# Four graph layers in one kernel: the order in which SyncE's queue loads and stores, and a tiny matmul in place of a sequencer wait ahead of the aggregations

## The chip, the cores and the metric

One core of a Trainium2 chip runs the whole program. The metric is the device time in microseconds; three runs of the kernel before gave 3080.77 us in the median (3079.28 to 3084.82).

## The reference

The input is 128 graphs of 64 nodes with 384 features, and a 64x64 adjacency matrix for each graph. Four blocks follow each other; each normalizes its input, applies ReLU, and adds its result to its input:

```
h = max(layernorm(x), 0); x = x + L0(h, adj)     # two graph layers
h = max(layernorm(x), 0); x = x + L1(h, adj, adj)   # attention, 12 heads
h = max(layernorm(x), 0); x = x + L2(h, adj)     # attention, 12 heads
h = max(layernorm(x), 0); x = x + L3(h, adj)     # two graph layers
```

L0, each of two layers: two projections of h give scores against h, `exp(u) * adj` divided by its row sum is the attention, and `relu(norm(attention @ (h W + b)))` the new h. L1 and L2: q, k, v, scores plus a bias made of adj, softmax, times v, output projection. L3, each of two layers: scores `h h^T`, softmax times adj, three projections of h for the part above, on and below the diagonal, the sum normalized, ReLU. All is float32.

## The kernel before

**Tiling.** Two times 64 nodes fill the 128 partitions, and two such rows are one group of 256 tokens (4 graphs): 32 groups. Two streams, 0 and 1, share them: group 2i + s belongs to stream s in round i, with i from 0 to 15 (`ITER` is 16). Every buffer exists once per stream. Weights and activations are split in a high and a low float32r part, and a projection is three matmuls for each block (`exact_product`, L161 to L163).

**Phases.** Phase 0 is L0 (`gcn0_phase`), phases 1 and 2 the attentions (`attention_phase`), phase 3 is L3 (`gcn3_phase`). Between two phases the activations go through DRAM (`x_after_0` to `x_after_2`), and all engines meet at a barrier.

**The order of work.** Each engine runs a list written out by hand (`GCN0_ORDERS`, `ATT_ORDERS`, `GCN3_ORDERS`; in each, the lists of TensorE, ScalarE, VectorE and GpSimd). A word is stage.stream, and a quote mark means that the stage works on the group of the round before. `agg_0.1'` is thus the aggregation of layer 0 for stream 1, one round late. Engines meet through counting semaphores, and each works its list strictly in order. One round of a stage list handles both streams.

**The head of a round.** `stat` on VectorE takes the statistics of `xin` (L504 in phase 0, L886 in the attentions, L1318 in phase 3) after `x_in` tells that the load has landed. GpSimd makes scale and shift of them (its own `stat`), ScalarE's `norm` writes h (L433, L829, L1231), and TensorE's `hT` transposes it (L628, L966, L1448). `xin` is free for the next load once `norm` (and, in the attentions, GpSimd's `xb`, L805) has read it.

**The DMA queue.** All loads and stores are issued by SyncE in one program order (`move_program`, L200 to L262), and it waits in place for whatever the next transfer needs. `load(s, i)` brings adjacency (L216) and x (L220, into `xin`) of round i. `store(s, i)` waits for `xout` of VectorE and writes it out (L224). `x_again(s, i)`, in phases 0 and 3 alone, loads x of round i a second time for the final addition (L368, L1144).

In the steady loop the sequence is store of stream 0, its second load of x, load of stream 0, and then the same three for stream 1: `store_and_reload(s, i - 2)` and `load(s, i, i - 1)` for each s.

**Ahead of an aggregation.** The products with the attention matrix are matmuls of 64x64 tiles (`agg`: L691 in phase 0, L1509 in phase 3) or 64x32 tiles (`pv0` to `pv2`, L1034, in the attentions, which consume `pT`, copied out of PSUM by ScalarE at L860). Before each of them stands `take_waits` (L119): `pe.nop(nofuse=True)`. The waits in front of it are then held by an instruction of TensorE's sequencer, and the first matmul behind it has none.

Of the kernel before, what the change touches and what calls it, by code (L numbers as in the profile page):

```python
# [12 lines left out]
STREAMS = 2  # L13
GROUPS = GRAPHS * NODES // TOK
ITER = GROUPS // STREAMS
HEADS = 12
HD = FEAT // HEADS
HT = HEADS * T
HPC = P // HD
BANK = 512  # L20
# [95 lines left out]
    return ps[:, bank:bank + 2, :].rearrange("p a b -> p (a b)")[:, 0:C * TOK].rearrange("p (c t) -> p c t", c=C)  # L116


def take_waits(pe):  # L119

    pe.nop(nofuse=True)


def quarters():
# [80 lines left out]
def move_program(nc, sp, g, phase, n_mats, rows, x_out, bufs, sems, adj_free, x_free, x_new,  # L205
                 x_again=None):

    def load(s, i, free=None, of=phase):
        group = i * STREAMS + s
        x_in, adj, kinds = g.sources[of]
        if free is not None:
            adj_free(s, free)
        sp.dma_start(g.adjin[s][:, 0:len(kinds)], adj[group][:, kinds[0]:kinds[-1] + 1:kinds.step])\  # L216
            .then_inc(g.adj_in[of][s], 16)
        if free is not None:
            x_free(s, free)
        sp.dma_start(g.xin[s][:], x_in[group]).then_inc(g.x_in[of][s], 16)  # L220

    def store(s, i):
        x_new(s, i)
        sp.dma_start(x_out[i * STREAMS + s], bufs[s].xout[:]).then_inc(sems.stored[s], 16)  # L224

    if phase == 0:
        for s in range(STREAMS):
            load(s, 0)
    if x_again:
        for s in range(STREAMS):  # L230
            x_again(s, 0)
    for dst, src in rows:
        sp.dma_start(dst, src.partition_broadcast(P)).then_inc(sems.params_in, 16)
    if n_mats > STAGED:
        sp.dma_start(g.w_raw[:, STAGED:], g.weights[phase][:, STAGED:]).then_inc(g.more_weights_in[phase], 16)

    if phase + 1 < len(g.weights):
        sp.wait_ge(g.hi_split[phase], n_mats)
        sp.wait_ge(g.lo_split[phase], n_mats)
        nxt = g.weights[phase + 1]  # L240
        sp.dma_start(g.w_raw[:, :STAGED], nxt[:, :STAGED]).then_inc(g.weights_in[phase + 1], 16)

    def store_and_reload(s, i):
        store(s, i)
        if x_again and (not isinstance(i, int) or i + 1 < ITER):
            x_again(s, i + 1)
    for s in range(STREAMS):
        load(s, 1, 0)
    with sp.Fori(2, ITER) as i:
        for s in range(STREAMS):  # L250
            store_and_reload(s, i - 2)
            load(s, i, i - 1)
    for s in range(STREAMS):
        store_and_reload(s, ITER - 2)
        if phase + 1 < len(g.sources):
            sp.wait_ge(sems.stored[s], 16 * (ITER - 2) + 1)
            load(s, 0, ITER - 1, of=phase + 1)
    for s in range(STREAMS):
        store_and_reload(s, ITER - 1)
    for s in range(STREAMS):  # L260
        sp.wait_ge(sems.stored[s], 16 * ITER + 1)

# [26 lines left out]
def gcn0_phase(nc, g, phase, x_out, b_lin, gain, beta, ln_cols):  # L289
# [20 lines left out]
    with ExitStack() as ctx:  # L310
        def sb(name, shape, dt=F32):
            return ctx.enter_context(nc.sbuf_tensor(f"{name}_{phase}", shape, dt))
        sems = phase_sems(nc, g, ctx, phase)
# [301 lines left out]
        def _(pe):  # L615
            pe.wait_ge(g.const_in, g.const_count)

            def layer(l):
# [62 lines left out]
                def agg(s, i):  # L681
                    b = bufs[s]

                    pe.wait_ge(dve_done[s], DV[s](f"lin_{l}", i))
                    pe.wait_ge(act_done[s], AC[s](f"aT_{l}", i))
                    take_waits(pe)
                    for half in range(2):
                        rows = slice(half * NODES, (half + 1) * NODES)
                        for t in range(T):
                            to = slice(t * NODES, (t + 1) * NODES)  # L690
                            mm = nc.tensor.matmul(b.ps[to, 2 * l + half, 0:FEAT], b.aT[rows, to], b.hw[rows, t],  # L691
                                                  start=True, stop=True, tile_position=(half * NODES, t * NODES))
                    mm.then_inc(pe_done[s], 1)
# [7 lines left out]
def attention_phase(nc, g, phase, bias_times, x_out, bv, bo):  # L701
# [13 lines left out]
    with ExitStack() as ctx:  # L715
# [241 lines left out]
        def _(pe):  # L957
# [66 lines left out]
            def pv(c):  # L1024
                def stage(s, i):
                    b = bufs[s]
                    pe.wait_ge(act_done[s], AC[s](f"pt{c}", i))
                    take_waits(pe)
                    for t in range(T):
                        for gr in range(2):  # L1030
                            rows = slice(gr * NODES, (gr + 1) * NODES)
                            for r in range(HPC):
                                h = c * HPC + r
                                mm = nc.tensor.matmul(  # L1034
                                    b.ps[r * HD:(r + 1) * HD, gr, c * P + t * NODES:c * P + (t + 1) * NODES],
                                    b.v[rows, t, h * HD:(h + 1) * HD], b.pT[rows, h, t * NODES:(t + 1) * NODES],
                                    start=True, stop=True, tile_position=(gr * NODES, r * HD))
                    mm.then_inc(pe_done[s], 1)
                return stage
# [19 lines left out]
def gcn3_phase(nc, g, phase, x_out, w_rows, gain, beta, ln_cols):  # L1059
# [19 lines left out]
    with ExitStack() as ctx:  # L1079
# [353 lines left out]
        def _(pe):  # L1433
            pe.wait_ge(g.const_in, g.const_count)

            def layer(l):
# [61 lines left out]
                def agg(s, i):  # L1498
# [1 line left out]

                    pe.wait_ge(dve_done[s], DV[s].all(i, (f"aT_{l}", 0), (f"w2_{l}", 0)))
                    pe.wait_ge(pool_done[s], PO[s](f"w0_{l}", i))
                    take_waits(pe)
                    for k, m in enumerate((UPPER, LOWER)):
                        for half in range(2):
                            rows = slice(half * NODES, (half + 1) * NODES)
# [126 lines left out]
```

## Time and profile before

| | us |
|---|---|
| median of three runs | 3080.77 |
| the profiled execution | 3084.82 |
| its span in the trace | 3082.8 |
| TensorE busy (matmul) | 2819.1 |
| VectorE busy | 2039.2 |
| ScalarE busy | 1212.1 |
| GpSimd busy | 1251.4 |

The trace was taken in one execution; the span is the time from the first to the last instruction, and what lies around it is 2.0 us. Lines written L161 are lines of the kernel before. Phase 0 lasts to about 898 us, phase 1 to about 1546 us, phase 2 to about 2197 us, and phase 3 to the end. PE stands for TensorE's matmuls, PEld for its weight loads, DVE for VectorE, ACT for ScalarE, POOL for GpSimd, and SPq for SyncE's queue. A line of the timeline merges equal instructions that follow each other (x6, x24); what stands in brackets is idle time of the engine ahead of it and who ended it. A float32 matmul that is no transpose shows up as two matmuls and two weight loads in the trace: the four of an aggregation are x8.

### The profile page before, as it was taken

How to read it: one execution, taken by the hardware profiler on the slowest of the kernel's cores; microseconds unless marked ns; L12 is line 12 of the kernel's file. 1: busy time of each engine (PE TensorE's matmuls, PEld its weight loads, DVE VectorE, ACT ScalarE, POOL GpSimd, SP SyncE). 2: the span in 40 equal slices, each digit the busy share in tenths (PEclk: the TensorE clock that was granted, in tenths of full speed). 3: DMA queues.
4: the chain of work that ended last, by engine and by line, in shares of the span. 5: the costliest groups of instructions: out<-in, count | busy, mean ns of one | idle time of the engine just before them, and what ended most of it. 6: DMA issues, size and time to landing. Idle time of an engine off the chain costs nothing. (4 is left out here: it accounts for less than half of the span.)

```text
span 3082.8 us, 82176 instructions
## 1 busy us (share of the span) xinstructions
PE 2819.1 (91%) x32768; PEld 2580.9 (84%) x32768; DVE 2039.2 (66%) x3932; ACT 1212.1 (39%) x1941; POOL 1251.4 (41%) x2315
## 2 busy tenths in 40 slices
PE   6999999999969999999879999999699999999997
PEld 6888888888868888888768888888588888888886
DVE  4666666666657777777657777777466666666666
ACT  3333333333323333333333333333344454445443
POOL 2211222221113333333223333333267777777767
PEclk9999999999989999999989999999799999999999
DMA  4121111111121111111121111111211111212120
GB/s 136 49 65 48 48 54 56 56 48 64 48 69 42 45 44 44 45 44 44 43 65 46 44 44 44 44 44 45 69 42 41 37 66 34 68 34 68 34 68 31
DMA packets 116483, 158.81 MB, mean 52 GB/s; under 512 B 8001, under 2 KB 112321, under 8 KB 116417
## 3 DMA queue, kind: packets, MB, share of 16 engines
q1 hardware_dynamic: 116416, 157.88, 15.8%
q8 instruction: 48, 0.79, 0.1%
q14 instruction: 19, 0.15, 0.0%
HBM read 107.52 MB, written 50.33 MB: 51 GB/s over the span
## 5 line engine op out<-in xcount | busy, mean ns | idle before, releaser
L161 PE MATMUL ps<-t_hi,w_hi 128*128 128x256 f32 x2304 | 663.6, 288 | 47.6 <-DVE t_lo L899 45.0
L162 PE MATMUL ps<-t_lo,w_hi 128*128 128x256 f32 x2304 | 648.3, 281 | 0.0
L163 PE MATMUL ps<-t_hi,w_lo 128*128 128x256 f32 x2304 | 647.9, 281 | 0.0
L161 PE MATMUL ps<-w_hi,t_hi 128*128 128x384 f32 x1536 | 532.9, 347 | 16.6 <-DVE t_lo L1349 12.9
L162 PE MATMUL ps<-w_lo,t_hi 128*128 128x384 f32 x1536 | 517.9, 337 | 0.0
L163 PE MATMUL ps<-w_hi,t_lo 128*128 128x384 f32 x1536 | 517.9, 337 | 0.0
L813 POOL TENSOR_TENSOR e<-e,factor 128x512 f32<-128x512 f32 x192 | 195.3, 1046 | 771.2 <-DVE factor L937 771.2
L161 PEld LDWEIGHTS ps<-t_hi,w_hi 128*128 128x128 f32 x2304 | 437.0, 190 | 77.6 <-DVE t_lo L899 54.3
L162 PEld LDWEIGHTS ps<-t_lo,w_hi 128*128 128x128 f32 x2304 | 437.3, 190 | 0.1
L163 PEld LDWEIGHTS ps<-t_hi,w_lo 128*128 128x128 f32 x2304 | 437.0, 190 | 0.0
L161 PEld LDWEIGHTS ps<-w_hi,t_hi 128*128 128x128 f32 x1536 | 288.5, 188 | 29.1 <-DVE t_lo L1349 14.8
L1195 POOL TENSOR_TENSOR hw<-hw,w_row 128x192 f32<-128x192 f32 x512 | 295.0, 610 | 36.6 <-ACT hw L1276 36.6
L162 PEld LDWEIGHTS ps<-w_lo,t_hi 128*128 128x128 f32 x1536 | 289.1, 188 | 0.0
L163 PEld LDWEIGHTS ps<-w_hi,t_lo 128*128 128x128 f32 x1536 | 288.6, 188 | 0.0
L943 DVE TENSOR_TENSOR o_lo<-ps,o_hi 128x768 fp32r<-128x768 f32 x64 | 61.3, 957 | 331.6 <-ACT o_hi L868 331.6
L416 POOL TENSOR_TENSOR rstd<-mv,pos_half 128x2 f32<-128x2 f32 x64 | 44.2, 690 | 560.1 <-DVE mv L593 560.1
L849 ACT ACTIVATE k<-ps 128x768 f32<-128x768 f32 x64 | 52.0, 813 | 397.5 <-PE ps L163 397.5
L1276 ACT ACTIVATE hw<-ps 128x768 f32<-128x768 f32 x128 | 103.5, 809 | 205.4 <-PE ps L163 205.4
L844 ACT ACTIVATE q<-ps 128x768 f32<-128x768 f32 x64 | 52.1, 814 | 292.1 <-PE ps L163 292.1
L805 POOL TENSOR_TENSOR xout<-xin,bo_row 128x192 f32<-128x192 f32 x256 | 143.5, 594 | 0.0
L161 PE MATMUL ps<-w_hi,o_hi 128*128 128x384 f32 x384 | 133.0, 346 | 5.7 <-DVE o_lo L943 3.8
L161 PE MATMUL ps<-w_hi,swap_hi 128*128 128x384 f32 x384 | 134.5, 350 | 0.0
(150 smaller groups left out, 6041.4 us busy)
## 6 DMA issues: line engine op xcount, KB each, us to landing
x_after<-xout SPq DMA_DIRECT2D x96, 384.0 KB, 2.5
xin<-x_after SPq DMA_DIRECT2D x96, 384.0 KB, 3.4
xin<-in_x SPq DMA_DIRECT2D x32, 384.0 KB, 4.1
x<-in_x SPq DMA_DIRECT2D x32, 384.0 KB, 3.6
x<-x_after SPq DMA_DIRECT2D x32, 384.0 KB, 4.6
out<-xout SPq DMA_DIRECT2D x32, 384.0 KB, 2.9
w_raw<-in_w SPq DMA_DIRECT2D x4, 2304.0 KB, 8.9
adjin<-in_adj SPq DMA_DIRECT2D x32, 256.0 KB, 3.5
```

Of the source, the lines that this page charges most:

```text
L161: nc.tensor.matmul(out, lhs_hi, rhs_hi, start=(k == 0), stop=False)
L162: nc.tensor.matmul(out, lhs_hi, rhs_lo, start=False, stop=False)
L163: last = nc.tensor.matmul(out, lhs_lo, rhs_hi, start=False, stop=(k == len(terms) - 1))
L416: nc.gpsimd.tensor_tensor(b.rstd[:], b.mv[:, :, 1], g.pos_half[:, 0:T], ALU.pow).then_inc(pool_done[s], 1)
L805: ins = nc.gpsimd.tensor_tensor(b.xout[:, rows, at], b.xin[:, rows, at], bo_row[:, at], ALU.add)
L813: nc.gpsimd.tensor_tensor(b.e_rows[:, c * n:(c + 1) * n], b.e_rows[:, c * n:(c + 1) * n], b.factor[:, c * n:(c + 1) * n].unsqueeze(2).broa ...
L844: nc.scalar.activation(b.q[:], b.ps_row, ACT.Copy).then_inc(act_done[s], 1)
L849: nc.scalar.activation(b.k[:], b.ps_row2, ACT.Copy).then_inc(act_done[s], 1)
L943: nc.vector.tensor_tensor(b.o_lo_by_graph, b.ps_o, b.o_hi_by_graph.bitcast(F32), ALU.subtract)\
L1195: ins = nc.gpsimd.tensor_tensor(b.hw[:, rows, m, at], b.hw[:, rows, m, at], w_row[l][m][:, at], ALU.add)
L1276: nc.scalar.activation(b.hw[:, :, m], b.ps_w[m], ACT.Copy).then_inc(act_done[s], 1)
```

## The change

Two things change. `take_waits` becomes `take_wait`: instead of the sequencer's instruction, TensorE executes a matmul of 128 rows, 32 columns and one moving column, of the identity with itself, into the last column of a PSUM bank that nothing reads there, and that matmul carries the last wait. And SyncE's steady loop now issues the loads of both streams first and then, for both streams, store and second load of x. At the end of a phase the stores of round 14 of both streams stand ahead of the next phase's first loads, which now wait for those stores to have landed.

```diff
--- before.py
+++ after.py
@@ -116,9 +116,9 @@
     return ps[:, bank:bank + 2, :].rearrange("p a b -> p (a b)")[:, 0:C * TOK].rearrange("p (c t) -> p c t", c=C)
 
 
-def take_waits(pe):
-
-    pe.nop(nofuse=True)
+def take_wait(nc, g, b, bank=1):
+
+    nc.tensor.matmul(b.ps[0:HD, bank, BANK - 1:BANK], g.ident[:, 0:HD], g.ident[:, 0:1], start=True, stop=True)
 
 
 def quarters():
@@ -240,23 +240,22 @@
         nxt = g.weights[phase + 1]
         sp.dma_start(g.w_raw[:, :STAGED], nxt[:, :STAGED]).then_inc(g.weights_in[phase + 1], 16)
 
-    def store_and_reload(s, i):
-        store(s, i)
-        if x_again and (not isinstance(i, int) or i + 1 < ITER):
-            x_again(s, i + 1)
-    for s in range(STREAMS):
-        load(s, 1, 0)
+    def turn(i):
+        for s in range(STREAMS):
+            load(s, i, i - 1)
+        for s in range(STREAMS):
+            store(s, i - 1)
+            if x_again:
+                x_again(s, i)
+    turn(1)
     with sp.Fori(2, ITER) as i:
+        turn(i)
+    if phase + 1 < len(g.sources):
         for s in range(STREAMS):
-            store_and_reload(s, i - 2)
-            load(s, i, i - 1)
-    for s in range(STREAMS):
-        store_and_reload(s, ITER - 2)
-        if phase + 1 < len(g.sources):
-            sp.wait_ge(sems.stored[s], 16 * (ITER - 2) + 1)
+            sp.wait_ge(sems.stored[s], 16 * (ITER - 1) + 1)
             load(s, 0, ITER - 1, of=phase + 1)
     for s in range(STREAMS):
-        store_and_reload(s, ITER - 1)
+        store(s, ITER - 1)
     for s in range(STREAMS):
         sp.wait_ge(sems.stored[s], 16 * ITER + 1)
 
@@ -683,7 +682,7 @@
 
                     pe.wait_ge(dve_done[s], DV[s](f"lin_{l}", i))
                     pe.wait_ge(act_done[s], AC[s](f"aT_{l}", i))
-                    take_waits(pe)
+                    take_wait(nc, g, b, 2 * l + 1)
                     for half in range(2):
                         rows = slice(half * NODES, (half + 1) * NODES)
                         for t in range(T):
@@ -1025,7 +1024,7 @@
                 def stage(s, i):
                     b = bufs[s]
                     pe.wait_ge(act_done[s], AC[s](f"pt{c}", i))
-                    take_waits(pe)
+                    take_wait(nc, g, b)
                     for t in range(T):
                         for gr in range(2):
                             rows = slice(gr * NODES, (gr + 1) * NODES)
@@ -1500,7 +1499,7 @@
 
                     pe.wait_ge(dve_done[s], DV[s].all(i, (f"aT_{l}", 0), (f"w2_{l}", 0)))
                     pe.wait_ge(pool_done[s], PO[s](f"w0_{l}", i))
-                    take_waits(pe)
+                    take_wait(nc, g, b, 3)
                     for k, m in enumerate((UPPER, LOWER)):
                         for half in range(2):
                             rows = slice(half * NODES, (half + 1) * NODES)
```

In the attentions SyncE's loop stands as follows before, from the store of stream 0 (`xout0`) on; `adjin0` and `xin0` are the buffers of stream 0, ISA and REGISTER_ALU rows compute a semaphore's value or wait for it:

```order
69 L224 ISA
70 L224 DMA x_after_1<-xout0_1 128x2x384
71 L762 ISA
72 L216 ISA
73 L216 DMA adjin0<-in_adj 128x128
74 L765 REGISTER_ALU
75 L220 ISA
76 L220 DMA xin0<-x_after_0 128x2x384
77 L224 ISA
78 L224 DMA x_after_1<-xout1_1 128x2x384
79 L762 ISA
80 L216 ISA
```

and after, from the x load of stream 0 to the end of the loop's body:

```order
72 L220 ISA
73 L220 DMA xin0<-x_after_0 128x2x384
74 L761 ISA
75 L216 ISA
76 L216 DMA adjin1<-in_adj 128x128
77 L220 ISA
78 L220 DMA xin1<-x_after_0 128x2x384
79 L767 ISA
80 L224 ISA
81 L224 DMA x_after_1<-xout0_1 128x2x384
82 L224 ISA
83 L224 DMA x_after_1<-xout1_1 128x2x384
```

The load of stream 0 stood between the two stores; now it comes, over the loop's branch, behind the store of stream 1. In phases 0 and 3 it is the same with the second load of x behind each store.

On TensorE, in the attentions, the three aggregations of stream 0 (`pT0`, `v0`) and the transposes of h behind them (`h0`) stand before as

```order
1132 L1034 MATMUL ps0<-pT0_1,v0_1 32x64 [waits act_done0_1]
1133 L1034 MATMUL ps0<-pT0_1,v0_1 32x64 x15
1134 L1034 MATMUL ps0<-pT0_1,v0_1 32x64 [waits act_done0_1]
1135 L1034 MATMUL ps0<-pT0_1,v0_1 32x64 x15
1136 L1034 MATMUL ps0<-pT0_1,v0_1 32x64 [waits act_done0_1]
1137 L1034 MATMUL ps0<-pT0_1,v0_1 32x64 x15
1138 L966 MATMUL ps0<-ident,h0_1 128x128 [waits act_done0_1]
```

and after as

```order
1132 L121 MATMUL ps0<-ident 32x1 [waits act_done0_1]
1133 L1033 MATMUL ps0<-pT0_1,v0_1 32x64 x16
1134 L121 MATMUL ps0<-ident 32x1 [waits act_done0_1]
1135 L1033 MATMUL ps0<-pT0_1,v0_1 32x64 x16
1136 L121 MATMUL ps0<-ident 32x1 [waits act_done0_1]
1137 L1033 MATMUL ps0<-pT0_1,v0_1 32x64 x16
1138 L965 MATMUL ps0<-ident,h0_1 128x128 [waits act_done0_1]
```

Each of the three waits for ScalarE now stands on a matmul `32x1`, which is one more instruction ahead of the sixteen; the order of all others is the same. Over the program there are 32 groups with two such places in phase 0, three in each attention and two in phase 3, 320 in all.

## Rows read from the trace of the kernel before

**Rows 1.** The page, busy time of each engine over the span (part 1).

```profile
PE 2819.1 (91%) x32768; PEld 2580.9 (84%) x32768; DVE 2039.2 (66%) x3932; ACT 1212.1 (39%) x1941; POOL 1251.4 (41%) x2315
```

**Rows 2.** Waits (who waited for whom: us in total, times, longest).

```profile
PEld ps L1034 <- issue: 43.9, 186, 0.4
DVE x_st L1318 <- DMA xin<-x_after: 18.6, 16, 1.6
```

**Rows 3.** Timeline, phase 0, TensorE into one aggregation (start, us, engine, line).

```profile
484.46 0.28 PE L162 MATMUL ps<-t_lo,w_hi 128*128 128x256 f32 x1
484.58 0.28 PE L163 MATMUL ps<-t_hi,w_lo 128*128 128x256 f32 x1
484.79 0.88 PE L691 MATMUL ps<-hw,aT 64*64 64x384 f32 x8
```

**Rows 4.** Timeline, phase 0, the aggregation that waits (agg_0 of stream 0).

```profile
520.90 0.96 DVE L554 TENSOR_TENSOR hw<-ps,lin_row 128x768 f32<-128x768 f32 x1 [0.30 <-PE ps L163]
522.09 0.88 PE L691 MATMUL ps<-hw,aT 64*64 64x384 f32 x8 [0.32 <-DVE asum L577]
```

**Rows 5.** Timeline, phase 0, DMA queue of SP.

```profile
491.31 0.40 SPq L224 DMA_DIRECT2D x_after<-xout  x1
491.91 0.37 SPq L368 DMA_DIRECT2D x<-in_x  x1
493.18 0.37 SPq L220 DMA_DIRECT2D xin<-in_x  x1
531.71 0.37 SPq L220 DMA_DIRECT2D xin<-in_x  x1
```

**Rows 6.** Xin load issued at 493.18, phase 0: time to landing.

```profile
DMA to landing us min/median/max: 4.1/4.1/4.1
```

**Rows 7.** Timeline, phase 0, what reads stream 0's xin.

```profile
495.60 1.01 DVE L504 BATCH_NORM_STATS2 x_st<-xin 128x6 f32<-128x384 f32 x2
498.61 1.31 ACT L433 ACTIVATE h<-xin,x_shift,x_rstd 128x384 f32<-128x384 f32 x2 [2.23 <-POOL x_shift L395]
500.03 0.88 PE L628 MATMUL ps<-ident,h 128*128 128x128 f32 x6
```

**Rows 8.** Timeline, phase 3, DMA queue of SP.

```profile
2626.03 0.37 SPq L220 DMA_DIRECT2D xin<-x_after  x1
2627.39 0.38 SPq L1144 DMA_DIRECT2D x<-x_after  x1
```

**Rows 9.** Reload of x issued at 2627.39, phase 3: time to landing.

```profile
DMA to landing us min/median/max: 5.3/5.3/5.3
```

**Rows 10.** Timeline, phase 3, what reads stream 0's xin.

```profile
2630.65 1.02 DVE L1318 BATCH_NORM_STATS2 x_st<-xin 128x6 f32<-128x384 f32 x2
2633.59 1.31 ACT L1231 ACTIVATE h<-xin,x_shift,x_rstd 128x384 f32<-128x384 f32 x2
2635.83 0.82 PE L1448 MATMUL ps<-ident,h 128*128 128x128 f32 x6
```

**Rows 11.** Timeline, phase 3, TensorE behind agg_0.1 of the round before.

```profile
2618.20 0.44 PE L161 MATMUL ps<-w_hi,t_hi 128*128 128x384 f32 x1 [0.91 <-DVE t_lo L1349]
```

**Rows 12.** Timeline, phase 1, DMA queue of SP.

```profile
1347.28 0.38 SPq L220 DMA_DIRECT2D xin<-x_after  x1
1356.51 0.40 SPq L224 DMA_DIRECT2D x_after<-xout  x1
```

**Rows 13.** Xin load issued at 1328.02, phase 1: time to landing.

```profile
DMA to landing us min/median/max: 3.3/3.3/3.3
```

**Rows 14.** Timeline, phase 1, what reads stream 0's xin.

```profile
1359.35 1.01 DVE L886 BATCH_NORM_STATS2 x_st<-xin 128x6 f32<-128x384 f32 x2
1361.64 0.20 POOL L780 TENSOR_TENSOR x_shift<-x_mv,neg_one 128x2 f32<-128x2 f32 x1
1363.67 1.32 ACT L829 ACTIVATE h<-xin,x_shift,x_rstd 128x384 f32<-128x384 f32 x2
1365.05 0.87 PE L966 MATMUL ps<-ident,h 128*128 128x128 f32 x6 [0.63 <-ACT h L829]
```

## The prediction

> **What bounds the kernel now.** I read the page first. TensorE is busy for 2819.1 us of the span of 3082.8 [rows 1], and the chain that ended last runs almost wholly through it, so a microsecond that TensorE waits or works more is a microsecond of the run, unless it already waits for something else at that place. The second view is the list of waits. TensorE's own waits are short and many. Two entries concern this change: the weight loads of the attentions' small products sit idle 186 times for 43.9 us in all ahead of L1034, at the places where the sequencer holds the wait; and in phase 3 VectorE waits 16 times for the load of `xin`, up to 1.6 us [rows 2]. So in phase 3 the loads of x already come in the moment of their use, or after it. The third view is the timeline of one round in each phase, with SyncE's queue beside the first reader of `xin` and the transposes of h on TensorE [rows 5, 7, 8, 10, 12, 14].
>
> **The reordered queue.** The order within a stream does not change (load, store, load, store). What changes is what stream 0's load stands behind. It was behind stream 0's own store; now it is behind stream 1's store too, and SyncE waits in place for stream 1's `xout`. Stream 1's load stays where it was, behind its own store, with two more transfers ahead of it. The only thing that gets freer is stream 1's store, and no engine waits for that. So for each phase the question is when stream 1's `xout` is ready, and when stream 0's `xin` is needed. The reordering first touches the load of round 2, so 14 of the 16 rounds of each phase are affected.
>
> *Phase 0.* Stream 0's load is issued at 531.71, far ahead of its use. In the round shown, stream 1's store goes out at 491.31, its second load of x at 491.91, and stream 1's own x load at 493.18, fourth in that burst [rows 5]. After the change the same slot, fourth behind the same store, is stream 0's x load. That transfer landed 4.1 us after its issue [rows 6]: 493.18 + 4.1 = 497.3, with a little for the loop's branch that now lies in between 497.4. VectorE's statistics of stream 0 stand at 495.60, so they start 1.8 us late, and VectorE has nothing it may do ahead of them. From statistics to `norm` it is 498.61 - 495.60 = 3.01 us, `norm` takes 1.31, and from there to TensorE's transposes it is about 0.06 (1363.67 + 1.32 to 1365.05 in the attention) [rows 7, 14]. TensorE took its transposes at 500.03, straight behind its own work, with h only just ready. Now h is ready at 498.61 + 1.8 + 1.31, and the transposes start at 501.78: 1.75 us of idle TensorE. 14 rounds make 24.5 us. The delay does not die out, since `xout` of stream 1 itself hangs on TensorE's aggregation of the same round: the loop from there over store, load, statistics, `norm` and the transposes becomes longer than TensorE's own work between the two, and every round is longer by the difference.
>
> *Phase 3.* Here both `xout` are ready together, and all eight transfers go out in one burst. Stream 0's x load is the fourth, issued at 2626.03; VectorE reads it at 2630.65. After the change it is the sixth, behind exactly the bytes that today's sixth (the second load of stream 1's x, issued at 2627.39, landing 5.3 us later) stands behind: it lands at 2632.7 [rows 8, 9, 10]. Statistics 2.05 us late; h ready at 2633.59 + 2.05 + 1.31; transposes at 2637.0 in place of 2635.83: 1.18 us, times 14 is 16.5 us.
>
> *Phases 1 and 2.* Stream 0's load goes out at 1347.28, stream 1's store at 1356.51 [rows 12]. After the change the load follows that store: 1356.51 + 1.27 (the way from one transfer to the next but one, as 491.91 to 493.18) + 0.2 for the branch (my estimate) = 1358.0, and with 3.3 us of an undisturbed load [rows 13] it lands at 1361.3, where VectorE wants it at 1359.35. Part of that is covered: GpSimd takes the statistics only at 1361.64, when it is done with its softmax products. With 3.01 us from statistics to `norm`, `norm` starts at 1364.3 in place of 1363.67 [rows 14], and TensorE, which already waits 0.63 us for h here, waits 0.65 us more. 14 rounds in two phases: 18.2 us.
>
> The loads that bring a phase's first groups now wait until the stores of round 14 have landed, but a whole last round lies between them and the barrier. The two remaining stores still come last. I count that at nothing; without that cover it would be one load, some 4 us, at three boundaries.
>
> The queue's part: 24.5 + 16.5 + 18.2 = 59 us.
>
> **The tiny matmul.** *What it adds.* When the wait is over long before, the sequencer's instruction costs nothing. A matmul does cost. Two projections start 0.12 us apart, but the first 64x64 tile starts 0.21 us behind the last of them [rows 3]: TensorE pays 0.09 us when it turns from the full array to a part of it. The new matmul is 32 columns wide over all 128 rows, a third shape, so that turn is paid once more, and it comes in two passes because it is float32. I take 0.17 us (twice 0.09). Bounds: nothing, if it fits into the 0.09 us that is paid anyway, and 0.42 us, two full distances of 0.21.
>
> The Trainium skill, page "TensorE: Matmul & The Clock Gate", section "Wait — 56ns, not 53.3ns?", says that start-to-start between matmuls never drops below about 25 ns however few columns move. By that rule alone two passes are 0.05 us, and an estimate from it for the matmul's part would be some 4 us in place of 13. The rows above show a change of shape, which that floor does not hold.
>
> *What it saves.* A wait held by the sequencer ends late: VectorE's `hw` ends at 520.90 + 0.96 = 521.86, and the aggregation starts at 522.09, 0.23 us later [rows 4]; a wait on the matmul itself takes 0.06 [rows 14]. In the steady loop two registers are computed and one of the two waits stays with the sequencer, so I take 0.10 of the 0.17 as saved where TensorE really waits (bounds 0 and 0.17). Such a place then costs 0.07.
>
> *Where it counts.* In phase 0, a round has four aggregations. Stream 1's layer 0: 0.17. Stream 0's layer 0 waits: 0.07. The one ahead of it is covered by that wait (0.32 us idle [rows 4]), and stream 0's layer 1 stands just ahead of the transposes that now wait anyway. Together 0.24, times 16 is 3.8 us. In phase 3 three count in full and the waiting one 0.07: today the 0.91 us idle behind it [rows 11] would hide it, but it starts the chain to `xout`, which now decides. 0.58 times 16 is 9.3 us. In the attentions all 192 stand at ScalarE's copies of `pT`, and behind them TensorE idles 0.63 us for h, and more from now on; the added time ends inside that. Nothing. The matmul's part: 13 us.
>
> **Sum.** 59 + 13 = 72 us on the profiled execution's own 3084.8 (span 3082.8 and 2.0 around it), which is 4 us above the median of the three runs. From the median, 3080.8 + 72 = 3153 us.
>
> **The rivals.**
>
> *The matmul alone costs.* Stream 0's load might land in time after all: for it speaks that a transfer is small against a round and that the queue's share of busy time is low; against it, that phase 3 waits today and that in phase 0 the new slot is read off an actual transfer. Then phase 0 pays for one more aggregation: 3.8 + 2.7 + 9.3 = 16 us, 3097 us. If besides the matmul fits into the gap it is no change.
>
> *The attentions hide it.* If the load lands 0.7 us sooner than I reckon (nothing else is in flight beside one store), the slack on GpSimd takes all of it: 72 - 18 = 54 us, 3135 us.
>
> *Dearer all round.* If the matmul costs 0.42 us, phase 0 and 3 pay 0.25 more at five places of a round, 20 us, and loads that land 0.5 us later than reckoned in 56 rounds (the burst holds more bytes) add 28: 3153 + 48 = 3201 us.
>
> *Faster.* The earlier release is on the path everywhere and the matmul is free: the two waiting aggregations of a round gain 0.17 in 32 places, 5.4 us, and the attentions gain once for each of 64 groups (the three copies follow each other, so only the last release counts), 11 us. With loads that are hidden this gives 3064 us. It decides from the point where the matmul costs less than 0.17 us and h no longer ends the wait behind the products; against it speaks the 0.63 us [rows 14].
>
> That the change does not do what it says in the loop (the wait stays with the sequencer) would only take the 0.10 us saved, 3 us, and lies within the forecast.
>
> **How the numbers follow.** Forecast as summed 0.63, attentions hidden 0.15, dearer 0.12, matmul alone 0.07, faster 0.03. Below: the queue at 1.5, 0.5 and 0.2 us a round is 21 + 7 + 6 = 34, with a matmul that costs almost nothing, 3115 us. Above: 1.95, 1.3 and 1.1 us are 27 + 18 + 31 = 76, with the matmul at 0.42 (33 us) 3190; I stop at 3186. A measurement of this kernel can tell about 0.2%, 6 us, from no change. Faster 0.03; same 0.03, which is nearly half of the "matmul alone" case; slower 0.94.
>
> **What would show it.** In the changed kernel, VectorE's first reader of `xin` in phase 0 should have a wait for the DMA of stream 0 in each round, which it has not now, of 1.8 us; in phase 3 of about 2 us ahead of stream 0's statistics; TensorE's transposes of h should show idle time of about 1.7 us in phase 0, 1.2 in phase 3 and 1.3 in the attentions, ended by ScalarE's h. A round should take 2.0 us more in phase 0, 1.7 in phase 3 and 0.65 in the attentions. The line of the tiny matmul should start 0.2 us behind the last projection and the aggregation about 0.17 behind it. I am wrong if stream 0's x load is issued ahead of stream 1's store, if it lands in under 2.5 us, or if TensorE makes up for the wait later in the round.

## The result, and the profile after

The changed kernel takes 3175.7 us (median of 4 runs, 3173.3 to 3180.0), beside 3080.1 us for the kernel before on the same chip: 1.0308 times as long, 95% interval 1.0291 to 1.0326, or 95.6 us more. The forecast was 72 us more, 3153 us, with a range up to 3186. The direction and the mechanism of the waits hold; the size does not. 24 us are missing, and the terms were off in both directions.

Page and waits of the changed kernel (busy time of each engine; then who waited for whom: us in total, times, longest):

```profile
PE 2881.0 (91%) x33408; PEld 2633.1 (83%) x33408; DVE 2047.8 (65%) x3932; ACT 1215.9 (38%) x1941; POOL 1251.3 (39%) x2315
...
PE ps L965 <- ACT h L828: 79.0, 64, 17.0
...
DVE x_st L885 <- DMA xin<-x_after: 54.3, 28, 2.2
...
DVE x_st L503 <- DMA xin<-in_x: 43.6, 15, 12.0
...
PE ps L627 <- ACT h L432: 34.4, 15, 19.3
...
DVE x_st L1317 <- DMA xin<-x_after: 21.0, 15, 1.9
```

Before, VectorE waited for `xin` in phase 3 only [rows 2], apart from the first load of the kernel. Now it waits in all four phases: 15 times in phase 0 (L503; 12.0 of the 43.6 us is that first load) and 28 times in the attentions (L885). PE's count rose from 32768 [rows 1] to 33408: 320 tiny matmuls of two passes.

Each phase is measured here from its first transposes of h to those of the next (phase 0 from the start of the kernel, phase 3 to its end). The profiled executions then differ by 50.8 us in phase 0 (forecast 28.3), 23.9 in the attentions (18.2) and 14.7 in phase 3 (25.8).

**Phase 0, one round.** The timeline, SyncE's queue and what waits behind it (start, us, engine, line; in brackets the idle time before it):

```profile
691.89 0.40 SPq L224 DMA_DIRECT2D x_after<-xout  x1
692.38 0.42 SPq L367 DMA_DIRECT2D x<-in_x  x1
693.34 0.34 SPq L216 DMA_DIRECT2D adjin<-in_adj  x1
693.97 0.37 SPq L220 DMA_DIRECT2D xin<-in_x  x1
694.62 0.35 SPq L216 DMA_DIRECT2D adjin<-in_adj  x1
695.22 0.37 SPq L220 DMA_DIRECT2D xin<-in_x  x1
...
698.71 1.02 DVE L503 BATCH_NORM_STATS2 x_st<-xin 128x6 f32<-128x384 f32 x2 [2.47 <-DMA xin<-in_x]
...
699.94 0.92 DVE L553 TENSOR_TENSOR hw<-ps,lin_row 128x768 f32<-128x768 f32 x1
...
701.73 1.30 ACT L432 ACTIVATE h<-xin,x_shift,x_rstd 128x384 f32<-128x384 f32 x2 [4.80 <-POOL x_shift L394]
...
700.99 0.22 PE L121 MATMUL ps<-ident 128*32 128x1 f32 x2 [1.15 <-DVE hw L553]
701.14 0.88 PE L690 MATMUL ps<-hw,aT 64*64 64x384 f32 x8
703.09 0.87 PE L627 MATMUL ps<-ident,h 128*128 128x128 f32 x6 [1.08 <-ACT h L432]
...
DMA to landing us min/median/max: 4.7/4.7/4.7
```

The order is the predicted one: stream 1's store and second load, then the loop's branch, then stream 0's `adj` and `xin` (693.97), fourth in the burst. The last row is the landing of that load: 4.7 us, not the 4.1 of [rows 6]. This round is one of the later ones: over phase 0's 14 rounds the landing took 4.1 to 5.2 us, 4.4 in the median. VectorE stands 2.47 us for it. TensorE pays in two places, not one: `hw` (699.94) is queued on VectorE behind the late statistics, so stream 0's second aggregation waits 1.15 us (0.5 to 1.6 over the rounds), and the transposes wait another 1.08 (the same in every round).

**The granted clock.** Windows of 3.4 us in the round at 533 us (length, busy time and instructions of PE, PEld, DVE, ACT, POOL, then PEclk, DMA share, GB/s), and below them the whole of phase 0's rounds:

```profile
526.80:530.20 3.40, 2.91 (x25) 2.70 (x23) 1.29 (x6) 0.01 (x1) 0.00 (x0) 1.00 0.65 244
530.20:533.60 3.40, 1.37 (x13) 0.70 (x14) 2.51 (x9) 1.71 (x3) 1.82 (x7) 1.00 0.00 0
533.60:537.00 3.40, 3.40 (x18) 3.40 (x17) 1.51 (x2) 2.68 (x6) 0.73 (x2) 0.50 0.00 0
537.00:540.40 3.40, 3.40 (x31) 3.40 (x30) 1.91 (x9) 1.36 (x3) 1.44 (x3) 0.99 0.00 0
...
60.00:860.00 800.00, 752.08 (x6350) 682.01 (x6350) 481.31 (x1236) 271.39 (x505) 148.89 (x337) 0.98 0.15 48
```

The last of these windows in the kernel before:

```profile
60.00:860.00 800.00, 774.70 (x6618) 703.96 (x6619) 508.86 (x1309) 287.63 (x537) 158.95 (x359) 1.00 0.17 52
```

In the second window TensorE worked 1.37 us only: there lie the wait of 1.07 us and most of the one of 1.45. In the third it is granted 0.50, the 1.2 GHz level instead of 2.4, just when the transposes and products are ready. At half speed 3.4 us give 1.7 us of work less. The trace of the changed kernel shows this in 8 of phase 0's rounds, one after the other, and once more in the last; the 8 take 57.3 to 58.5 us, the others from the second on 55.6 to 56.5; before, every one takes 53.7 or 53.8 and the clock stays full. The forecast had no such term. The waits alone do not tell which rounds have a fall: two rounds with 0.62 and 0.64 us at the aggregation, and the same 1.08 at the transposes, are one with a fall and one without. What decides it stays open.

**An attention round and phase 3.** The timeline of phase 1, then that of phase 3:

```profile
1376.10 0.40 SPq L224 DMA_DIRECT2D x_after<-xout  x1
1377.07 0.36 SPq L216 DMA_DIRECT2D adjin<-in_adj  x1
1377.69 0.40 SPq L220 DMA_DIRECT2D xin<-x_after  x1
1380.98 1.02 DVE L885 BATCH_NORM_STATS2 x_st<-xin 128x6 f32<-128x384 f32 x2 [1.97 <-DMA xin<-x_after]
1383.92 1.30 ACT L828 ACTIVATE h<-xin,x_shift,x_rstd 128x384 f32<-128x384 f32 x2 [0.54 <-POOL x_shift L786]
1385.28 0.88 PE L965 MATMUL ps<-ident,h 128*128 128x128 f32 x6 [1.14 <-ACT h L828]
...
2704.23 0.40 SPq L224 DMA_DIRECT2D out<-xout  x1
...
2707.66 0.37 SPq L220 DMA_DIRECT2D xin<-x_after  x1
...
2712.26 1.02 DVE L1317 BATCH_NORM_STATS2 x_st<-xin 128x6 f32<-128x384 f32 x2 [1.49 <-DMA xin<-x_after]
...
2716.63 0.87 PE L1447 MATMUL ps<-ident,h 128*128 128x128 f32 x6 [0.53 <-ACT h L1230]
```

Stream 0's store in the round of [rows 8], in the trace before:

```profile
2624.14 0.40 SPq L224 DMA_DIRECT2D out<-xout  x1
```

In the attention the load lands 3.3 us after its issue and TensorE's wait for `h` grew from 0.63 [rows 14] to 1.14. In phase 3 VectorE waits 1.49 us, but only 0.53 us of it reaches TensorE.

### The profile page after: what moved, and what is told of

Same layout as the page of the kernel before. It is cut to its first block and busy times, and to the rows that moved or that the text cites. A ratio compares the mean times of both kernels' runs of the same rounds, so it can differ in the third digit from the quotient of the medians.

```text
span 3172.1 us, 83110 instructions
## 1 busy us (share of the span) xinstructions
PE 2881.0 (91%) x33408; PEld 2633.1 (83%) x33408; DVE 2047.8 (65%) x3932; ACT 1215.9 (38%) x1941; POOL 1251.3 (39%) x2315
## 5 line engine op out<-in xcount | busy, mean ns | idle before, releaser
L1194 POOL TENSOR_TENSOR hw<-hw,w_row 128x192 f32<-128x192 f32 x512 | 294.7, 610 | 39.2 <-ACT hw L1275 39.0
L415 POOL TENSOR_TENSOR rstd<-mv,pos_half 128x2 f32<-128x2 f32 x64 | 44.1, 690 | 577.8 <-DVE mv L592 577.8
```

Of the source, the lines that this page charges most:

```text
L415: nc.gpsimd.tensor_tensor(b.rstd[:], b.mv[:, :, 1], g.pos_half[:, 0:T], ALU.pow).then_inc(pool_done[s], 1)
L1194: ins = nc.gpsimd.tensor_tensor(b.hw[:, rows, m, at], b.hw[:, rows, m, at], w_row[l][m][:, at], ALU.add)
```

## The experiments

Theory A: each part of the change costs by itself. The order of the queue costs waits for `xin`, and these waits in turn cost the granted clock; the tiny matmul is a small constant. Theory B: the tiny matmul is far dearer than reckoned and makes up what is missing. In all runs the kernel before was timed on the same chip: 3082.6 us beside the first four runs, 3082.1 beside the next four, 3080.3 beside the last.

In the short diffs QUEUE stands for the order in which a phase's loads and stores are put into SyncE's queue: old as in the kernel before, new as in the changed one.

### The queue order alone, the tiny matmul alone

```
 queue order     take_wait
 new             pe.nop(nofuse=True)        (first)
 old             the tiny matmul            (second)
```

> The new order of the queue in all four phases, with the sequencer's wait of the kernel before. The changed kernel took 95 us more than the one before. Theory A (the queue is nearly all of it: stream 0's load waits for stream 1's store, and the loop over load, statistics, norm and transposes sets the round; of the tiny matmuls only those that are under no wait cost): 75 to 90 us more than before, about 3162. Theory B (the 320 tiny matmuls cost 0.15 us each wherever they stand, 49 us in all, and the queue the rest): 46 us more, 3126.

> The tiny matmul at all 320 places, with the queue of the kernel before. In the changed kernel the two passes of the tiny matmul lie 0.05 us apart and the aggregation starts 0.10 behind the second: 0.15 us. Theory A: 0.15 us counts where TensorE waits for nothing there, which is three aggregations of a round in phase 0 less the one ahead of a wait (2) and three in phase 3, 5 x 16 x 0.15 = 12 us, a little more for the two that wait, nothing in the attentions: 10 to 15 us more than before, 3092. Theory B: 49 us, 3129.

Measured: 3161.7 us, ratio 1.0252 (1.0235 to 1.0269), 79.0 us more, for the queue; 3098.9 us, ratio 1.0051 (1.0034 to 1.0068), 16.3 us more, for the matmul. Together 95.3, and the whole change measured 95.6: the parts add up. Theory B falls: it had 46 us for the queue and 49 for the matmul. The queue cost 20 us more than the forecast's 59; the matmul 3 more than its 13, and a little more than the 10 to 15 of theory A.

### Phase 0: how much of it is the clock

```diff
-    QUEUE = old in all phases
+    QUEUE = new in phase 0, old in the others      (both runs)
+    # second run: 4 products of 128x128 with the identity, output unread,
+    # ahead of stream 0's second aggregation, and 4 ahead of its transposes
```

> The new queue in phase 0 alone, sequencer's wait. In the trace of the changed kernel phase 0 is 50.8 us longer. Theory A: 46 to 50 us more than before, 3128, for a round of 56 us in place of 53.7, and 58 where TensorE's granted clock falls in it. Theory B: about 28 us as forecast, 3108, the rest being the tiny matmul's.

> As the one before, and TensorE computes four products of the identity with itself (128x128, float32, into PSUM columns that nothing reads) ahead of stream 0's last aggregation and four ahead of its transposes of h, some 0.9 us in each of the two waits that the late load makes. They are additional work, and the output is that of the reference. Theory A1 (of phase 0's 50 us some 15 come from TensorE's clock, which falls to half in 8 of the rounds because TensorE idles more): the falls in phase 0 go away and the run is 10 to 16 us shorter than the run without the products, though it does more. Theory A2 (the late load alone makes the 50 us, the falls are by chance): the same time as without, within 3 us, and as many falls.

Measured: 3126.7 us, ratio 1.0146 (1.0130 to 1.0163), 44.1 more, a little under the 46 to 50 of theory A and far from the 28 of B; with the products 3116.7 us, ratio 1.0108 (1.0091 to 1.0125), 34.0 more. Doing more work is 10 us faster. The timeline of the filled run at one round, and its window over the rounds of phase 0:

```profile
684.26 1.05 PE L133 MATMUL ps<-ident 128*128 128x128 f32 x8
686.60 0.88 PE L759 MATMUL ps<-hw,aT 64*64 64x384 f32 x8 [1.29 <-DVE hw L617]
687.40 1.16 PE L133 MATMUL ps<-ident 128*128 128x128 f32 x8
688.68 0.88 PE L693 MATMUL ps<-ident,h 128*128 128x128 f32 x6
...
60.00:860.00 800.00, 771.37 (x6574) 701.39 (x6575) 489.27 (x1256) 277.62 (x518) 149.73 (x344) 1.00 0.16 51
```

The same window of the run without them:

```profile
60.00:860.00 800.00, 747.35 (x6302) 677.69 (x6303) 488.03 (x1253) 274.56 (x513) 149.15 (x343) 0.99 0.16 51
```

The unfilled run has 5 rounds with a fall of the clock (57.1 to 57.5 us, 57.3 in the mean) and one more fall in the last round; its rounds without one take 55.3 to 56.6, 55.9 in the mean. The filled run has no fall in phase 0's rounds, and they take 56.0 in the mean. So the products did not shorten a round whose clock was full; they took the falls away. The unfilled trace is the mildest of its four executions: 3122.1 us at a mean granted clock of 0.981, where the longest took 3130.0 at 0.978; the filled ones took 3114.5 to 3118.0 at 0.985 to 0.983. That the work was not for free the control shows, with the same products in the old order:

```diff
-    QUEUE = new in phase 0
+    QUEUE = old in all phases
```

> A control for the run with filler products: the same four and four 128x128 products with the identity in phase 0 (one place ahead of stream 0's second aggregation, one ahead of its transposes), their output unread, but in the old queue order, where TensorE hardly waits at these places. Four take 0.9 to 1.0 us. If theory A is right (in the new order these products lie inside waits, and what they brought was the granted clock), they cost here what is not covered by waits of 0.3 us each: 2 x 0.6 x 15 = 18 us, 3095 to 3105 us, with the clock full in phase 0 with or without them. If instead such products shorten the round by themselves, for instance by keeping other work in step, the time stays at 3082 or falls.

Measured: 3110.7 us, ratio 1.0094 (1.0078 to 1.0109), 30.4 more, dearer than expected: the round takes 55.5 to 55.6 us, 1.8 more. The clock is full with or without them here, and they lengthen a round. So they cost the old order 30 us and gave the new one 10: the waits of the new order are room for them, and the clock is what the filler buys back.

### Phase 0: is it the slot in the queue, or what is in flight

```diff
 def turn(i):
     for s in range(STREAMS):
         load(s, i, i - 1)
+    for s in range(STREAMS):
+        x_again(s, i - 1)
     for s in range(STREAMS):
         store(s, i - 1)
-        x_again(s, i)
```

> The new queue order in phase 0 alone, but with each stream's second load of x (the one for the residual) issued one turn later, behind both streams' first loads of x. The first x load of stream 0 then still stands behind stream 1's store, but one slot nearer to it. Theory A (the round is long because this load is late, and part of the loss is the granted clock that falls when TensorE's waits grow): the load is issued and lands 0.5 to 0.7 us earlier after stream 1's xout, the round takes 0.5 to 0.7 us less, 14 rounds give 7 to 10 us, and the clock should fall in fewer rounds than the six of the same phase with the reload ahead, which gives up to 10 us more: 3107 to 3120 us beside 3126.7 for the reload ahead. Theory B (the landing is set by the bytes in flight in the burst, not by the slot in SyncE's queue): the bytes in flight are the same and the time stays within 3 us of 3126.7.

Measured: 3093.3 us, ratio 1.0033 (1.0019 to 1.0048), 11.2 more instead of 44.1. Both expectations missed; A's direction is right, its size far too small. The timeline behind stream 1's store, which goes out at 715.15:

```profile
716.10 0.37 SPq L222 DMA_DIRECT2D adjin<-in_adj  x1
716.77 0.40 SPq L226 DMA_DIRECT2D xin<-in_x  x1
...
720.21 1.02 DVE L561 BATCH_NORM_STATS2 x_st<-xin 128x6 f32<-128x384 f32 x2 [0.55 <-DMA xin<-in_x]
...
724.59 0.87 PE L685 MATMUL ps<-ident,h 128*128 128x128 f32 x6 [0.52 <-ACT h L490]
...
DMA to landing us min/median/max: 3.4/3.4/3.4
```

The load goes out 1.62 us behind the store where it was 2.08 (693.97 - 691.89), and it lands 3.4 us after its issue where it was 4.7. From store to landing that is 5.0 in place of 6.8 us in the two rounds shown. Over 14 rounds the landing took 3.3 to 4.0 us here, 3.6 in the median, against 4.4 in the changed kernel. So the second load of x, 384 KB just ahead in the queue, had cost about 0.5 us as a slot and 0.8 us in flight. The aggregation no longer waits, the round takes 54.2 to 54.9 us, and no round of phase 0 has a fall of the clock. So 33 of phase 0's 44 us hang on this one transfer standing ahead of the load, not on stream 1's store: about 1.3 us in each clean round, some 18 us, and the falls of the clock with it, which make up most of the rest.

### The other phases, one by one

```diff
-    QUEUE = old in all phases
+    QUEUE = new in phases 1 and 2, old in 0 and 3    (first)
+    QUEUE = new in phase 3, old in 0, 1 and 2        (second)
```

> The new queue order in the two attentions alone, with the sequencer's instruction kept at the aggregations. By the forecast's term it is 28 rounds of 0.65 us, 18 us, so 3099 to 3101 us. By the traces of the kernel with the whole change, the clean round grew by only 0.5 us (14 us) and the granted clock fell in about seven rounds at 1.7 us each (12 us): 26 us together, 3105 to 3110 us, with falls inside the attentions' rounds in the record of TensorE's clock. If the attentions' part of the loss came from phase 0 before them (a stream that enters the attention late), it is under 10 us here: below 3093 us.

> The new queue order in phase 3 alone, with the sequencer's instruction kept. The forecast's term is 14 times 1.18 = 16.5 us: 3098 us. Theory A, from the changed kernel's trace (the wait ahead of the transposes grew by 0.69 us only, and the clock did not fall in this phase): 14 times 0.6 to 0.7 = 8 to 10 us, 3089 to 3093 us, and no falls of the clock in its rounds.

Measured: 3108.2 us, ratio 1.0080 (1.0064 to 1.0097), 26.1 more; and 3092.2 us, ratio 1.0032 (1.0021 to 1.0044), 10.2 more. Both as expected from the changed kernel's trace, neither as forecast. 44.1 + 26.1 + 10.2 = 80.4, against 79.0 for the new order in all phases. Windows of the first run over phase 1 and phase 2:

```profile
1000.00:1530.00 530.00, 480.67 (x8097) 454.81 (x8095) 373.43 (x427) 196.14 (x268) 186.13 (x321) 0.99 0.14 43
1640.00:2180.00 540.00, 490.44 (x8230) 463.75 (x8231) 380.29 (x436) 199.60 (x273) 188.93 (x327) 0.98 0.14 43
```

Of the attentions' 28 rounds, 17 keep the full clock and take 38.8 to 39.5 us, 39.2 in the mean, in place of 38.5. Eleven have a stretch at the lower clock and take 39.4 to 40.0, 39.8 in the mean: 28 x 0.74 = 21 and 11 x 0.57 = 6 us. The expectation had the total right and the split wrong, 14 and 12. In phase 3 a round takes 53.6 to 54.3 from the second on in place of 53.1, with no fall of the clock.

### Loads ahead of older stores

```diff
 with sp.Fori(2, ITER) as i:
     for s in range(STREAMS):
-        store_and_reload(s, i - 2)
         load(s, i, i - 1)
+    for s in range(STREAMS):
+        store_and_reload(s, i - 2)
```

This in phases 0 and 3 of the kernel before.

> A version meant to be better than both: in phases 0 and 3, both streams' loads of round i go out ahead of the stores of round i-2 (in the kernel before, stream 0's store and its second load of x stand ahead of its load, and stream 1's behind those); the attentions keep the old order, and the sequencer's instruction stays. Theory A says that the slot of the x load behind the late xout is what costs: in phase 3 of the kernel before, VectorE already waits up to 1.6 us for this load, and here it no longer stands behind a store. Then 0 to 0.5 us a round is gained in phase 3 and nothing in phase 0: 3075 to 3083 us. If in these rounds TensorE's own work hides it, no change. Slower than 3090 would speak against theory A: it would mean that the later store of an older round holds up the work, by the buffer of xout.

Measured: 3081.3 us, ratio 0.9999 (0.9989 to 1.0009): no change. The entry of VectorE's waits for `xin` in phase 3, 18.6 us in 16 waits [rows 2], is gone from its list, and nothing came of it, since in the kernel before TensorE's transposes there stood behind TensorE's own work. It did not beat the kernel before; no version tried here did.

### What the tiny matmul pays for

```
 take_wait, old queue order in all three
 first:   pe.nop(nofuse=True), then the tiny matmul of 128 rows by 32 columns
 second:  pe.nop(nofuse=True), then one of 64 by 64 (attentions 64 by 32)
 third:   two of the tiny matmuls, the first holds the waits
```

> Old queue order; the sequencer's instruction stays and holds the waits, and the tiny matmul (128 rows by 32 columns) follows behind it. Beside the same matmul holding the waits itself (3098.9 us) this takes away only the earlier release. By the forecast that was worth 0.10 us at two waiting aggregations of each of 32 rounds, 6 us: 3105 us. By the traces, which show 0.10 us from the end of the awaited instruction to TensorE with the sequencer and 0.04 with the matmul, it is 0.06 x 64 = 4 us: 3103 us. If the release never decided anything: 3099 us, the same as with the matmul alone.

> As the run with the sequencer's wait and the tiny matmul behind it, but the tiny matmul has the tile of the aggregation that follows (64 by 64, in the attentions 64 by 32, at row and column 0), still one column and float32. It writes to a column that nothing reads, or that is written again before it is read. Theory: what costs is the turn of the array from one tile shape to another, 0.10 us, once more for each tiny matmul; two passes by themselves take 0.05. Then this one pays only the passes: a third of the 16 us of the matmul's part, so 8 to 12 us less than the same run with 128 by 32: 3090 to 3097 us. Rival: an instruction pair costs about 0.15 whatever its tile, and the two runs are equal within 3 us.

> Old queue order, two tiny matmuls in place of one at each aggregation, the first of which holds the waits. Theory: the second has the tile of the first and adds its two passes only, 0.05 to 0.06 us each, at three places in each of 32 rounds: 5 us more than one (3098.9), 3104 us. Rival: each tiny matmul costs its whole 0.15 us again: 14 to 16 us more, 3114 us. The attentions should stay at 38.5 us a round in both cases, as the time ends inside the wait for h.

Measured: 3099.2 us, ratio 1.0058 (1.0044 to 1.0072); 3090.4 us, ratio 1.0031 (1.0018 to 1.0043); 3105.7 us, ratio 1.0080 (1.0066 to 1.0093). The timeline of the first run at an aggregation that does not wait:

```profile
489.09 0.28 PE L170 MATMUL ps<-t_hi,w_lo 128*128 128x256 f32 x1
489.30 0.22 PE L128 MATMUL ps<-ident 128*32 128x1 f32 x2
489.45 0.88 PE L749 MATMUL ps<-hw,aT 64*64 64x384 f32 x8
```

Of the second run, with the aggregation's own tile:

```profile
499.84 0.28 PE L172 MATMUL ps<-t_hi,w_lo 128*128 128x256 f32 x1
500.04 0.21 PE L129 MATMUL ps<-ident 64*64 64x1 f32 x1
500.06 0.55 PE L751 MATMUL ps<-hw,aT 64*64 64x384 f32 x3
500.12 0.19 PE L129 MATMUL ps<-ident 64*64 64x1 f32 x1
```

And of the third:

```profile
490.00 0.28 PE L169 MATMUL ps<-t_hi,w_lo 128*128 128x256 f32 x1
490.20 0.29 PE L127 MATMUL ps<-ident 128*32 128x1 f32 x4
490.42 0.88 PE L748 MATMUL ps<-hw,aT 64*64 64x384 f32 x8
```

From the last projection it is 0.21 us to the next shape in each case, as in [rows 3]. From the tiny matmul to the aggregation's first product it is 0.15 with the third shape, 0.02 with the same tile, and 0.22 with two. The 0.02 is not the whole price: the tiny matmul's second pass then stands among the aggregation's own products, at 500.12. From the last projection to the instruction behind such an aggregation it is 1.01 us in the kernel before, 1.16 with the third shape, 1.11 with the same tile and 1.23 with two. So the tiny matmul costs 0.15 us there, the tile of what follows takes 0.05 off, and two more passes cost 0.07.

In the whole kernel the same tile saves 8.9 of 18.9 us, within the 8 to 12 that theory A expected, but the 10 us left are about half and not the third that it gave to the passes alone. The second matmul adds 9.1 us (25.4 more than the kernel before, where one matmul had 16.3), between theory A's 5 and the rival's 14 to 16 and nearer to theory A. The attentions stay at 38.5 us a round in all three. The Trainium skill, page "TensorEngine Tiling (Array Packing)", section "Key Properties", says that a switch of the tiling mode drains TensorE. The trace fits it: behind the last pass of the third shape the aggregation starts 0.10 us later, behind the first pass of its own tile 0.01 to 0.02. The drain itself it does not show.

Whether the sequencer or the matmul holds the waits makes no difference that the totals can tell: 18.9 us more than the kernel before with the sequencer ahead, 16.3 with the matmul alone, and the intervals overlap. A form in which the aggregation's own first matmul holds the waits, with nothing before it, was not tried.

## Why the prediction was right or wrong, point by point

| Part | Forecast | Measured alone |
|---|---|---|
| Queue, phase 0 | 24.5 | 44.1 |
| Queue, phases 1 and 2 | 18.2 | 26.1 |
| Queue, phase 3 | 16.5 | 10.2 |
| Queue, all | 59 | 79.0 |
| Tiny matmul | 13 | 16.3 |
| Sum | 72 | 95.3 (whole change 95.6) |

- *Which load gets late, and why.* Right. Stream 0's x load is issued behind stream 1's store, and VectorE, ScalarE and TensorE wait for it in this order. The delay does not die out: every round is longer.
- *Phase 0's term, "14 rounds make 24.5 us".* Mis-sized. In the round shown the landing, taken as 4.1 us, measured 4.7, and the statistics are 2.5 us late and not 1.8: they stand 6.8 us behind stream 1's store (691.89 to 698.71), where it was 4.3 (491.31 [rows 5] to 495.60 [rows 7]). Over the 14 rounds they stand 6.2 to 7.3 us behind it, 6.4 in the median, so 2.1 late. TensorE's clean round grew by 2.2 us in the run with this part alone, 30 us in 14 rounds. The other 14 us are the clock.
- *The step that failed outright* is one that the prediction did not have: that idle TensorE costs more than its idle time. Every term turned waiting into time one to one. The trace shows 1.45 and 1.07 us of waits and then 3.4 us at half clock. That the waits cause the falls in phase 0 rests on the filled run, in which filling them took the falls away. For the attentions it is read off the traces alone, by rounds with and without a fall; no run filled their waits. The Trainium skill, page "TensorE: Matmul & The Clock Gate", section "HAM oscillation — how this bites in real kernels", describes a matmul kernel in which waits for transfers throttle TensorE again in every turn of the loop. Its waits, some 3 to 5 us, are longer than any in the changed kernel's steady rounds (at most 1.6), so that case is akin to this one and not the same; the falls themselves are measured here. It should have been a rival of its own.
- *Where TensorE idles.* "TensorE's transposes of h should show idle time of about 1.7 us in phase 0" was half right: 1.08 there, and 1.15 at the aggregation ahead of it, because VectorE's `hw` stands behind the late statistics. In the round shown the sum, 2.2 us, is what was forecast plus the later landing.
- *Phase 3's term, 1.18 us a round.* Over-sized. The sixth slot was right, but the load landed 4.6 us after its issue and not the 5.3 of [rows 9]: the statistics stand 8.0 us behind stream 0's store (2704.23 to 2712.26), where the trace before has 6.5 (2624.14 to 2630.65), so they are 1.5 us late and not 2.05. 0.53 us at the transposes remained, and the run with this part alone cost 0.73 us a round.
- *The attentions' term, 0.65 us a round.* Near for the rounds at full clock: 0.74 in the run with this part alone, 0.6 in the changed kernel. The falls of the clock add some 6 us. GpSimd's slack did not hide it, so that rival falls.
- *The tiny matmul, 0.17 us.* Near: 0.05 between its passes and 0.10 to the aggregation, 0.15. Its reason, one more turn of the array, holds in part: with the same tile a third of the 0.15 goes, and about half of the whole kernel's cost. The estimate of 0.05 us for two passes from the 25 ns of the Trainium skill, page "TensorE: Matmul & The Clock Gate", section "Wait — 56ns, not 53.3ns?", is near what two more passes took, 0.07, and a third of the 0.15 that the tiny matmul cost. Where it counts was off in both directions. "Together 0.24" in phase 0 was 0.4 (54.1 against 53.7 us a round); which of the two aggregations taken as covered cost too, no run separates. In phase 3 it was 0.45 (53.6 against 53.1) and not 0.58. The attentions' rounds at nothing were right: they stay at 38.5 us, and TensorE's wait for `h` shrinks from 0.63 to 0.48 us in the run with the matmul alone. What no term had are 3 us between the two attentions: from the last transposes of the first to the first of the second it is 56.3 us with the matmul alone, 53.4 before and 53.3 with the queue's order alone. Why is not shown.
- *The saving by an earlier release*, 0.10 us at waiting places, is near where it can be seen: from `hw` to the aggregation it is 0.28 us in the run with the matmul alone and 0.36 with the sequencer ahead of it, 0.08 less (before the change 0.23 [rows 4]). The total does not resolve it.
- *The phases' ends for free.* Consistent for the queue: in the changed kernel, from the last transposes of phase 0 to the first of the attention it is 65.5 us against 65.1, from the attentions to phase 3 55.1 against 55.7. Between the two attentions it is 56.4 against 53.4, but that is the tiny matmul's, as said above.

## What to carry to other kernels

A queue's order is priced by what stands directly ahead of the load that is needed next: look for a large transfer that nobody waits for, and put it behind. When a change adds idle time to the engine that sets the time, read the granted clock around the existing waits, and put a term or a rival for its fall beside the sum of the waits. A small instruction on TensorE can cost more by its shape than by its work: here the tile of what follows took away 8.9 of 18.9 us.

## What the runs showed of the hardware that was not expected

- More work can be faster: 8 products in each round, put where TensorE waited, took away the falls of the clock in phase 0's rounds and 10 us off the run.
- The clock fell though no single wait in the round shown was over 1.5 us; it followed two waits with a short aggregation between them, but the later rounds, without a fall, have the same two. Single waits ahead of the transposes went without a fall in phase 3 (0.3 to 0.9 us in the changed kernel, and one of 2.4 in the run with phase 3's order alone) and in the again-last run (0.5 to 1.1). In the changed kernel's attentions there are falls behind waits of 1.0 to 1.3 us and none behind others of 0.9 to 1.4, so the length of that wait does not decide it.
- The landing of one 384 KB load from issue, in the median of the rounds of phase 0: 3.3 us behind an `adj` load alone, 3.6 behind a store and an `adj` load (with four transfers queued behind it), 4.4 behind a store, a 384 KB load and an `adj` load, 4.1 in the same place of the kernel before. In the changed kernel single rounds lie between 4.1 and 5.2, so half of the step from 4.1 to the 4.7 of the round shown is the choice of the round. Why the median went from 4.1 to 4.4 stays open; the two transfers now queued behind the load are the difference that SyncE's queue shows.
